# Macaron block on one core: the last token group is normalised on VectorE instead of GpSimd, inside the first attention group

### What is the reference?

```python
x = L0_attn_x
x = x + 0.5 * _L0_ffn_ref(_layernorm(x, axis=-1), ...)
x = x + _L0_attn_ref(_layernorm(x, axis=-1), Wq, Wk, Wv, Wo)
x = x + 0.5 * _L0_ffn_ref(_layernorm(x, axis=-1), ...)

def _layernorm(x, axis=-1, eps=1e-05):
    m = jnp.mean(x, axis=axis, keepdims=True)
    v = jnp.var(x, axis=axis, keepdims=True)
    return (x - m) / jnp.sqrt(v + eps)
```

### Which lines change?

GpSimd no longer normalises the four tiles of the last token group; its reciprocal deviation of them moves from ahead of the third masking unit of the first attention group to ahead of the first. The four tiles are normalised on VectorE, as items "scale" in front of fills 7 to 10. The items "x1" move from fills 13, 15, 18 and 20 to fills 11, 13, 15 and 17, the four parts of the first product from 26, 29, 32 and 35 to 22, 25, 28 and 31.

```diff
-    def scale_on_pool(self, pool, t, j):
-        pool.wait_ge(self.rstd_done, t + 1)
-        self.nc.gpsimd.tensor_scalar(self.tokens(t, j), self.tokens(t, j), self.moments[:, j, 0:1],
-                                     self.rstd[:, j:j + 1], ALU.subtract, ALU.mult).then_inc(self.x_norm, 1)
-
@@ Plan.beside
         if g == 0:
-            return [(at, ("x1", j, 0)) for j, at in enumerate((13, 15, 18, 20))] + \
-                   [(at, ("product", QC + 1, k)) for k, at in enumerate((26, 29, 32, 35))]
+            return [(at, ("scale", j, 0)) for j, at in enumerate((7, 8, 9, 10))] + \
+                   [(at, ("x1", j, 0)) for j, at in enumerate((11, 13, 15, 17))] + \
+                   [(at, ("product", QC + 1, k)) for k, at in enumerate((22, 25, 28, 31))]
@@ GpSimd, ahead of each masking unit
-                if (g, u) == (0, 2):
+                if (g, u) == (0, 0):
                     norm1.reciprocal_deviation(pool, PROJECTED)
-                    pool.wait_ge(first.stored, 16 * TILES * NGROUP)
-                    norm1.scale_on_pool(pool, PROJECTED, 0)
-                    norm1.scale_on_pool(pool, PROJECTED, 1)
-                if (g, u) == (0, 3):
-                    norm1.scale_on_pool(pool, PROJECTED, 2)
-                    norm1.scale_on_pool(pool, PROJECTED, 3)
@@ VectorE, over the items of a group
+                    elif what == "scale":
+                        dve.wait_ge(first.stored, 16 * TILES * NGROUP)
+                        norm1.scale(dve, PROJECTED, a)
```

### Where does the old version spend its time?

How to read it: one execution, slowest core, us unless ns; L and a number is a source line. 1 busy time by engine, 2 the same in 40 slices (tenths; PEclk the granted TensorE clock), 3 DMA queues, 4 the chain that set the end, 5 groups by cost and what they waited for, 6 DMA issues and landing times.

```text
span 1412.7 us, 19570 instructions
## 1 busy us (share of the span) xinstructions
PE 1353.4 (96%) x7017; PEld 868.0 (61%) x7017; DVE 756.5 (54%) x1950; ACT 527.7 (37%) x992; POOL 294.8 (21%) x319
## 2 busy tenths in 40 slices
PE   4999999999999979999999999999999999999999
PEld 3788888888886633333333333334678888888887
DVE  5443544434447577788888888884442232321212
ACT  3322221222122134666677777776311111111111
POOL 1111142133133131233312111211102111121111
PEclk9999999999999989999999999999999999999999
DMA  5211113334006111432233452353680020110100
GB/s 178 85 45 63 60 31 108 138 144 127 30 18 156 20 37 20 64 63 51 50 52 50 66 151 41 50 127 122 182 295 28 0 90 0 45 46 1 60 1 30
DMA packets 95649, 103.29 MB, mean 73 GB/s; under 512 B 50640, under 2 KB 58832, under 8 KB 94784
## 3 DMA queue, kind: packets, MB, share of 16 engines
q1 hardware_dynamic: 92112, 101.68, 26.8%
q10 hardware_dynamic: 3440, 0.36, 0.2%
HBM read 67.08 MB, written 34.41 MB: 72 GB/s over the span
## 4 chain that ended last, share of the span: by engine, by line
PE 88%; DVE 5%; issue 3%; DMA 1%; ACT 1%; ACTq 1%; POOL 1%; SPq 1%; DVEq 0%; POOLq 0%
PE psum L1811 17%; PE psum L1159 17%; PE psum L1695 9%; PE psum L792 9%; PE psum L1135 9%; PE psum L1785 8%; PE psum L1674 8%; PE psum L468 3%; PE psum L1410 2%; PE psum L345 1%; PE psum L480 1%; DVE masked_scores L809 1%; PE psum L254 1%; DVE rowmax L806 1%; DMA recip_sb<-recips 1%
## 5 line engine op out<-in xcount | busy, mean ns | idle before, releaser
L1844 ACT ACTIVATE probs<-psum 128x512 f32<-128x512 f32 (+1 forms) x608 | 315.0, 579 | 148.2 <-PE psum L1674 143.1
L809 DVE CUSTOM_DVE_ANT_0 masked_scores<-psum,mask 128x128 bf16<-128x128 f32 (+3 forms) x512 | 234.3, 485 | 47.9 <-PE psum L792 42.0
L792 PE MATMUL psum<-k_stack,q_stack 96*128 96x512 bf16 (+3 forms) x768 | 230.2, 333 | 20.3 <-DVE rowmax L809 17.1
L1674 PE MATMUL psum<-q_stack,k_stack 98*128 98x512 bf16 (+1 forms) x608 | 219.4, 375 | 0.3 <-ACT probs L1844 0.3
L806 DVE TENSOR_REDUCE rowmax<-psum 128x1 f32<-128x512 f32 x256 | 176.0, 688 | 24.6 <-PE psum L792 22.9
L1695 PE MATMUL psum<-probs,v_ones 128*32 128x512 f32 (+3 forms) x1536 | 164.7, 501 | 4.6 <-POOL probs L1630 4.6
L792 PEld LDWEIGHTS psum<-k_stack,q_stack 96*128 96x128 bf16 x768 | 71.8, 98 | 155.7 <-DVE rowmax L809 90.6
L1630 POOL TENSOR_SCALAR_AFFINE_SELECT probs<-probs 128x512 f32<-128x512 f32 x128 | 81.8, 639 | 346.3 <-ACT probs L1844 322.6
L2013 DVE SCALAR_TENSOR_TENSOR ffn_hid<-ffn_hid,psum 128x512 f32<-128x512 f32 (+1 forms) x44 | 30.2, 686 | 187.5 <-ACT ffn_hid L1878 187.5
L1636 POOL TENSOR_TENSOR ffn_hidL<-ffn_hid,ffn_hidH 128x512 fp32r<-128x512 f32 (+1 forms) x44 | 56.8, 1292 | 344.4 <-ACT ffn_hidH L1884 344.4
L1674 PEld LDWEIGHTS psum<-q_stack,k_stack 98*128 98x128 bf16 x608 | 57.7, 98 | 96.1 <-ACT probs L1844 68.5
(11 more groups left out here) (158 smaller groups left out, 2583.3 us busy)
## 6 DMA issues: line engine op xcount, KB each, us to landing
q_stack<-q_parts SPq DMA_DIRECT2D x90, 128.0 KB, 4.5
q_parts<-parts SPq DMA_DIRECT2D x48, 128.0 KB, 1.8
ffn_x<-L_attn_x SPq DMA_DIRECT2D x4, 1024.0 KB, 6.2
ffn_res<-L_attn_x SPq DMA_DIRECT2D x4, 1024.0 KB, 8.2
x<-ffn_res SPq DMA_DIRECT2D x16, 256.0 KB, 2.1
context<-ctx_out SPq DMA_DIRECT2D x64, 64.0 KB, 2.4
o_res<-x SPq DMA_DIRECT2D x4, 1024.0 KB, 8.6
ctx_sb<-context SPq DMA_DIRECT2D x16, 256.0 KB, 7.3
```

What stands on the lines that cost most here:

```text
L792: self.nc.tensor.matmul(self.psum[:, bank, 0:keys], self.q[g % SLOTS][0:SROWS, hh, P * qt:P * qt + P], self.k[g % SLOTS][0:SROWS, k0:k0 + ...
L809: self.nc.vector.tensor_tensor_reduce(out=self.unused[:, n % plan.SRING, 0:keys], in0=scores, in1=self.mask[:, BANK - keys:BANK], scale=1. ...
L1674: nc.tensor.matmul(st_tile(g, n), k[slot][0:MROWS, P * kt:P * kt + P], q[slot][0:MROWS, hh:hh + together, q0:q0 + w], start=True, stop=Tru ...
L1844: nc.scalar.activation(probs_tile(g, u)[:, hh:hh + together, 0:units[u][2]], st_tile(g, a), ACT.Exp, scale=DH ** -0.5).then_inc(st_free, 1)
```

### How fast was the old version?

| | |
|---|---|
| time, median of 3 runs | 1413.64 us (1410.55 to 1413.99) |
| the profiled execution | 1414.45 us, span 1412.7 us |
| TensorE matmul busy | 1353.4 us (96%) |
| VectorE busy | 756.5 us (54%) |
| ScalarE busy | 527.7 us (37%) |
| GpSimd busy | 294.8 us (21%) |
| mean granted TensorE clock | 0.989 |
| chain that ended last | PE 88%, DVE 5%, issue 3%, POOL 1% |

### Did it help?

Change in run time: -0.5%.

| | before | after |
|---|---|---|
| time, median of 6 runs each | 1413.82 us (1410.55 to 1414.72) | 1406.75 us (1404.32 to 1407.73) |
| ratio after to before | | 0.995, 95% interval 0.9937 to 0.9963 |
| the profiled execution | 1414.45 us, span 1412.7 us | 1405.36 us, span 1403.3 us |
| mean granted TensorE clock | 0.989 | 0.994 |

The change makes the kernel faster by 7.1 us, 0.5%. The lines that the change pushed up have numbers 4 to 10 lower (the weighing matmul is L1685 for L1695, the mask L1620 for L1630). The timeline of the changed kernel, at the place of the earlier trace rows: start, duration, engine, line, and in brackets the idle time before and what ended it.

A forecast was written before the change was run, and what follows sets the result against it. VectorE was taken to set the pace from 503 us, broken at 517 us by GpSimd's late mask. Terms: -4.2 + 2.2 - 2 = -4.0 us, half a microsecond more for products; predicted 1409.2 us, 8 in 10 between 1405.5 and 1412.6 us.

The forecast's parts named there:

- The wait, -4.2 us: Near 517 us, both GpSimd waits of the weighing matmul should go, removing 3.53 + 0.70 = 4.2 us of TensorE idle.
- the half clock behind it, -2 us: After 521.4 us the clock should not drop without the long idle; VectorE's 3.5 us idle shrinks by perhaps 2 us.
- VectorE's normalising, +2.2 us: Four normalisations added on VectorE, 0.54 us each, cost 2.2 us in a stretch where VectorE has no slack.
- the earlier places, -0.5 us: Transposes and products move four fills earlier, where TensorE has slack; half a microsecond more gained for the products.
- The way to the other side: VectorE's normalisations starve TensorE near 510 us, the clock drops anyway: 1418 us; slower was given 0.07.
- That the gain reaches the end: Later stages start relative to the changed stretch, so its gain should reach the kernel's end.

The follow-up runs named there:

- second trace of before: The kernel before, unchanged, run again for another trace: 1412.20 us, ratio 0.9998 to before beside it.

### Why was the prediction right in its direction, and too small?

**The main cause.** GpSimd, normalising two tiles for 4.13 us, masked the next probabilities late; a weighing matmul on TensorE waited 3.53 us for them (3.16 in a second trace), the scores stood behind it in TensorE's order, and VectorE, which sets the pace, was left without scores, busy 3.06 of 6.40 us; behind that wait TensorE ran at half clock. With GpSimd's own normalising spread between its masks, and nothing else changed, the kernel took 1407.17 us where before took 1412.41, a ratio of 0.9958 (0.9943 to 0.9973), and the stretch that holds the change, measured from the first to the third of the steps in which VectorE cuts a group's row maxima (the maxima steps), was 6.24 us shorter than in the second trace of before. The change itself, with VectorE normalising, measured 0.995 (0.9937 to 0.9963), and its stretch is 0.17 us longer than that. So the wait, with what came behind it, is the gain; that VectorE normalises, and that the transposes and products stand earlier, moves next to nothing in sum.

**The wait, -4.2 us, and the half clock behind it, -2 us.** Right in kind and in the sum: 6.2 us were forecast for the end of GpSimd's waits and of the half clock; with GpSimd's work spread and all else in its order, 6.24 us are measured in the traces and 5.2 us in the medians (3.8 to 8.1 us by the interval). That the sum agrees so closely is in part luck. The two waits of 0.70 and 3.53 us are those of one trace; in a second trace of before the first is missing and the other is 3.16 us. By the second maxima step the kernel with GpSimd's work spread leads these two traces by 5.94 and 6.26 us, so what was lost beyond the waits is 1.7 us in one and 3.1 us in the other, where 2 were forecast. With the change both waits are gone, and the granted clock from 521.4 to 530 us, 0.68 before, is 1.00. Of the clock the Trainium skill (TensorE: Matmul & The Clock Gate, Part 1) says that a gate sits ahead of the array, that the engine's own activity sets it, and that the throttled state is the default. The traces agree as far as they show it: the clock fell to 0.50 1.3 us before the end of TensorE's idle 3.53 us, 1.3 us behind the idle 3.16 us, and also 1.6 us behind an idle 2.32 us where GpSimd did idle work of the old length in the changed kernel.

**VectorE's normalising, +2.2 us, and the earlier places, -0.5 us.** This is the step that was mis-sized: +1.7 us in sum were forecast, +0.17 us measured. The 0.17 us is the changed kernel's stretch beside that of the kernel with GpSimd's work spread, of which there is one trace; by the medians of one comparison the changed kernel is 1.3 us lower than it, with overlapping intervals. The single durations were right (0.54 to 0.63 us each). The forecast gave the normalising in full, as VectorE had no slack in the stretch. It had some: from 509 to 513 us, where the four normalisations came to stand, VectorE was busy 3.36 of 4.00 us before and 4.00 with the change; the row of before is

```profile
509.00:513.00 4.00, 4.00 (x25) 1.06 (x27) 3.36 (x15) 2.30 (x5) 2.97 (x4) 0.89 0.02 6
```

And the forecast gave the moves half a microsecond, as they go "into time where TensorE has slack" (four fills earlier, it said; that holds for the products, while the transposes moved two and three). With the transposes and products put back to their old places the kernel took 1407.57 us and its stretch grew by 2.04 us, so the places gave back about as much as the normalising cost. How this splits is open, and so is which of the moved items gives it: in the trace with the old places the clock stood at 0.50 from 509 to 513 us, where the changed kernel had 1.00 from 3 us ahead of its first moved transpose on, and VectorE idled 1.07 us there. As an estimate from these figures the places are worth 1 to 2 us.

**The way to the other side.** The strongest rival of the forecast was that VectorE's normalising starves TensorE and the clock drops all the same, with 1418 us. It didn't come: the granted clock is 1.00 from 509 to 540 us in the changed kernel's first trace. With VectorE's normalising doubled a drop did come in the one trace, at 0.62 from 519 to 523.5 us, and the stretch grew by 3.59 us for four operations of 0.53 to 0.86 us. So the mechanism that the forecast gave to a slower kernel, with a chance of 0.07, shows one step further, though even that kernel took 1408.56 us, 3.8 us less than before.

**That the gain reaches the end.** Right: the changed kernel leads the second trace of before by 6.07 us at the third maxima step and by 6.74 us at the sixteenth. The 0.7 us on top come at two later groups: from the eighth to the ninth step, and from the fifteenth to the sixteenth, 27.89 us before and 27.54 after. The kernel with GpSimd's normalising spread has 27.9 us in both as well, those in which VectorE normalises 27.5. From the eighth to the ninth it is one gap: VectorE waits 0.70 us for a score matmul before and 0.35 us after. What makes it is open.

**The sum.** 4.4 us were forecast (the terms add up to 4.5), 7.1 and 6.5 us measured in two comparisons; the measured 1406.75 us lies inside the range of 1405.5 to 1412.6 us, near its lower end. The missing part is the 1.5 us of the mis-sized step and the 0.7 us at the two later groups; the rest of the 7.1 us is within the spread of the runs, to which a chance drop of the clock adds some 1.5 us.

### What carries over to other kernels?

An engine with 21% busy time, here GpSimd, can stop all others, if a short operation that everyone waits for stands behind a long one in its order: look at what stands ahead of each short link, and put the long work behind it or in the gaps, before giving it to another engine. Price a wait of TensorE of some microseconds with the half clock that may follow it: beyond the waits of 4.2, 3.2 and 2.3 us in three traces here, 1.7, 3.1 and 2.3 us more were lost. When an engine that sets the pace gets more work in a stretch, look in the same stretch for what can be put elsewhere, as the places of other items may be worth as much as the work itself. And compare at a fixed step of the work in two traces of each kernel, as one chance drop of the clock, some 1.5 us here, is a fifth of the effect.

### What did the runs show of the hardware?

- The granted clock drops to half at moments that differ between executions of the same instructions: from 554 us in one of two traces of the kernel before, at 567 to 572 us in one of the other kernels. With the first, the third maxima step came 36.13 us after the second, and 34.55 us in the other trace; the other drop cost 1.5 us. Just ahead of the place of the first, TensorE was busy 1.20 of 2 us in both traces of before (552 to 554 and 551 to 553 us), and only in one the clock dropped. The Trainium skill (TensorE: Matmul & The Clock Gate, Part 1) says that how long a kernel's start runs cold varies between runs of one kernel. The traces show the like at later places: near the kernel's start the half clock lasted from 42 to 49 us in one trace of before and from 43 to 47 us in the other, and at the start of attention it lasted to 509 us in both traces of the changed kernel and past 512 us in the kernel that has the same instructions up to there (the change with the transposes and products at their old places).
- GpSimd takes 2.08 us and VectorE 0.54 us for the same 128x512 normalisation. Where both ran at once some operations became slower: with the change a mask of GpSimd beside VectorE's normalisation took 0.81 us instead of 0.64, and where GpSimd's idle normalisations were put into the changed kernel a VectorE normalisation beside one of them took 0.93 us, while the next, also beside them, took 0.59.
